# The first group's stacked query and key rows fetched in two parts by column block, each with waits of its own

## The chip, the cores and the metric

The kernel runs on one core of one Trainium2 chip. The metric is device time in microseconds (us) of one execution. The core has TensorE (matrix products, PE in the profile), VectorE (DVE), ScalarE (ACT), GpSimd (POOL) and SyncE (SP, which here only issues transfers), each with an instruction stream that runs in order. They meet through semaphores.

## The reference, cut to what matters

Four residual layers on a tensor of 2 x 1024 tokens of 128 values: a memory attention, a mixture of experts, a second attention and a channel mix. The change lies in the second attention, which is full attention (no mask) with 16 heads of 8 values:

```python
query = qt_c + qt_r                 # low-rank projections, one of the two with a rotary factor
key = kt_c + kt_r
value = heads(ct_kv @ Wu_v_w + Wu_v_b)
attn = jnp.einsum('bhqd,bhkd->bhqk', query, key) / scale
attn = jax.nn.softmax(attn, axis=-1)
out = jnp.einsum('bhqk,bhkd->bhqd', attn, value)
...
x = x + _layernorm(_L1_attn_ref(_layernorm(x, axis=-1), ...), axis=-1)
```

## The kernel before, in words

All of this is in `second_attention`. Queries and keys are float32 values that are each split into three bfloat16 parts, so that a product of two of them is a sum of products of parts. The parts of all pairs are stacked as rows over the partitions: 8 values x 9 pairs give 72 rows, and one matmul over these rows gives the scores.

**Preparation.** The 2048 tokens are taken in four blocks of 512 columns (`NJ` is 4, index j; blocks 0 and 1 are the first batch element, 2 and 3 the second). For each block TensorE projects (`prepare_tensor`), VectorE adds the rotary terms and ScalarE, VectorE and GpSimd split queries and keys into three parts (`prepare_scalar`, `prepare_vector`, `prepare_gpsimd`). VectorE also does the normalisation of blocks 2 and 3 in between, with rows that GpSimd gathers by indirect transfers (L150). SP stores each block's parts to two DRAM tensors, `parts_q` and `parts_k` (L1610, three transfers of 128 KB for queries and three for keys), as soon as they are split; `parts_out[j % 2]` counts what has landed there.

**Stacking.** There are eight groups (`NG`) of one batch element and four heads. A group's rows are read back from DRAM with repetition: `stack` fetches `QS` (queries) and `KS` (keys) for the first products and for the scores (L1390, L1391), `stack_halves` fetches `QH` and `KH` (L1400, L1401), a second copy at partitions 64 to 127 whose keys are those of the second column block alone. Each is three transfers of 24 or 16 rows, so a group has twelve. `stacked` and `halved` count what has landed. SP issues the first group's twelve after the parts of blocks 0 and 1 have landed, then the parts of blocks 2 and 3, then groups 1 and 2 (L1659 to L1671).

**The attention loop.** Each group is two units (`u`, 16 in all) of 512 queries, so unit 0 is group 0 with queries of column block 0, and unit 1 the same group with queries of column block 1. A unit has 16 row steps t, one for a head and 128 queries. `row_scores` (L1741, L1742) makes a step's scores against all 1024 keys in two matmuls that run side by side: L1741 on rows 0 to 63 against the keys of block 0 (QS, KS), L1742 on rows 64 to 127 against those of block 1 (QH, KH). VectorE takes the row maxima from them (L1868). Two such pairs of banks alternate, so a row step waits for the maximum two steps earlier. When a unit's 16 maxima are there, GpSimd splits them (L1689 to L1695), TensorE turns them (L1750), ScalarE copies them out (L1821) and GpSimd sends them into `QS` as three more rows (L1700). From step 24 on (`LEAD`) TensorE also makes the transposed scores with these rows (L1760), ScalarE their exponentials (L1828), and TensorE the weighted values (L1771).

What sets the order: every engine's stream is written out in Python, so it is fixed. TensorE runs the whole preparation before row step 0; it waits for a group's rows at the group's first row step, every 32 steps:

```python
if t % (2 * NS) == 0:
    pe.wait_ge(stacked[g % NQ], 16 * 6 * (g // NQ + 1))
    pe.wait_ge(halved[g % 2], 16 * 6 * (g // 2 + 1))
```

Of the kernel before, what the change touches and what calls it, by code (L numbers as in the profile page):

```python
# [29 lines left out]
NH1, DH1 = 16, 8  # L30
DC = 64
NB = 512
# [15 lines left out]
def offsets(pack):  # L48
    at, out = 0, {}
    for name, n in pack:  # L50
        out[name] = (at, n)
        at += n
    return out, at
# [14 lines left out]
def build(nc, packA, packB, packC, x_in, mem, out):  # L68
    offA, nA = offsets(PACK_A)
    offB, nB = offsets(PACK_B)  # L70
    offC, nC = offsets(PACK_C)
    ctx = ExitStack()
    with ctx:
        def sb(name, shape, dt=F32, c=ctx):
            return c.enter_context(nc.sbuf_tensor(name, shape, dt))

        def sem(name):
            return ctx.enter_context(nc.semaphore(name))

        WA = sb("WA", [P, nA])  # L80
        WB = sb("WB", [P, offB["WgT"][0]])
        WE = sb("WE", [P, E, 2 * I + 3 * D])
        held = [(offA, WA), (offB, WB)]

        def w(name):

            for off, t in held:
                if name in off:
                    a, n = off[name]
                    return t[:, a:a + n]  # L90

        ident = w("ident")
        idb = sb("idb", [P, P], BF16)
        X = sb("X", [P, TT, D])
        Y = sb("Y", [P, TT, D])
        stats, mv = sb("y_stats", [P, TT, 6]), sb("y_mv", [P, TT, 2])
        epsc = sb("epsc", [P, 1])
        ps = ctx.enter_context(nc.psum_tensor("ps", [P, 8, NB], F32))
        loaded_a, loaded_b, loaded_c, loaded_x = sem("loaded_a"), sem("loaded_b"), sem("loaded_c"), sem("loaded_x")

        y_summed, y_stats_done = sem("y_summed"), sem("y_stats_done")
        norm_sems = {n: sem("rn_" + n) for n in (*NORM_SEMS, "xn_scalar", "xn_vector")}

        def y_statistics(k):

            return RowStatistics(stats, mv, y_summed, y_stats_done, TT * k)

        def norm(number, c, banks, out=None, places=None):

            return ResidualNorm(nc, c, norm_sems, ident, ps, X, Y, y_statistics(number), epsc, number, banks, out, places)  # L110

        ATT = sb("ATT", [P, TT, D])
        zeros = sb("zeros", [P, D])
        chosen = Chosen(nc, sb, sem, WE)


        n0 = norm(0, ctx, (0, 1, 2, 3), places=(Y, ATT))
        n1 = norm(1, ctx, (7, 6, 0, 0), places=(Y, ATT))
        n2 = norm(2, ctx, (4, 5, 6, 7), places=(Y, ATT))
        first_layer(nc, sem, w, ident, idb, ps, X, Y, n0, epsc, WA, WB, packA, packB, x_in, mem,  # L120
                    loaded_a, loaded_b, loaded_x, WE, offB, zeros, chosen, loaded_c)
        WC = sb("WC", [P, nC])
        held.append((offC, WC))
        XNT = sb("XNT", [P, TOK])
        experts(nc, sem, w, ident, ps, XNT, Y, n0, n1, y_statistics(1), loaded_b, WE, WC, packC, loaded_c, chosen)
        second_attention(nc, sem, w, ident, idb, ps, XNT, Y, ATT, n1, n2, loaded_c, chosen)
        channel_mix(nc, sem, w, ident, ps, XNT, Y, n2, norm, y_statistics(3), out)


# [854 lines left out]
def wait(eng, sem, value):  # L984

    if isinstance(value, int) and value <= 0:
        return
    eng.wait_ge(sem, value)
# [367 lines left out]
                sp.wait_ge(y_stored[0], 16 * NT)  # L1356


def second_attention(nc, sem, w, ident, idb, ps, XNT, Y, ATT, n1, n2, loaded_c, chosen):

    NG = B * NH1 // 4
    NU = 2 * NG
# [2 lines left out]
    NP8 = 8 * DH1  # L1365
# [4 lines left out]
    with ExitStack() as c0:  # L1370
        def sb(name, shape, dt=F32):
            return c0.enter_context(nc.sbuf_tensor("sa_" + name, shape, dt))

        VA = sb("VA", [P, NG, KC, 4, DH1 + 1])
        XNR, ATT = ATT, ATT[:, :, :].rearrange("p (b q) (g f) -> p b q g f", b=B, g=4)

        parts_q = nc.dram_tensor("parts_q", [3, NG * DH1, 2, 4, NB], BF16, kind="Internal").ap()
        parts_k = nc.dram_tensor("parts_k", [3, NG * DH1, 2, 4, NB], BF16, kind="Internal").ap()
        QS, KS = sb("QS", [P, NQ, 2, 4, NB], BF16), sb("KS", [P, NQ, 2, 4, NB], BF16)
        QH, KH = sb("QH", [P, 2, 2, 4, NB], BF16), sb("KH", [P, 2, 4, NB], BF16)  # L1380
        rows_set, parts_out = sem("sa_rows_set"), (sem("sa_parts_out0"), sem("sa_parts_out1"))
        stacked, halved = [sem("sa_stacked%d" % n) for n in range(NQ)], [sem("sa_halved%d" % n) for n in range(2)]
        zeroed, vg_ready = sem("sm_zeroed"), sem("sm_vg_ready")

        def stack(sp, g):

            for i in range(3):
                rows = slice(3 * DH1 * i, 3 * DH1 * (i + 1))
                q_i = parts_q[i, DH1 * g:DH1 * (g + 1), :, :, :].unsqueeze(0).to_broadcast([3, DH1, 2, 4, NB])
                sp.dma_start(QS[rows, g % NQ, :, :, :].rearrange("r u h n -> r (u h n)"), q_i).then_inc(stacked[g % NQ], 16)  # L1390
                sp.dma_start(KS[rows, g % NQ, :, :, :].rearrange("r u h n -> r (u h n)"),  # L1391
                             parts_k[:, DH1 * g:DH1 * (g + 1), :, :, :]).then_inc(stacked[g % NQ], 16)

        def stack_halves(sp, g):

            for i in range(3):
                m = 3 if i < 2 else 2
                rows = slice(NP8 + 3 * DH1 * i, NP8 + DH1 * (3 * i + m))
                q_i = parts_q[i, DH1 * g:DH1 * (g + 1), :, :, :].unsqueeze(0).to_broadcast([m, DH1, 2, 4, NB])
                sp.dma_start(QH[rows, g % 2, :, :, :].rearrange("r u h n -> r (u h n)"), q_i).then_inc(halved[g % 2], 16)  # L1400
                sp.dma_start(KH[rows, g % 2, :, :].rearrange("r h n -> r (h n)"), parts_k[0:m, DH1 * g:DH1 * (g + 1), 1, :, :]  # L1401
                             ).then_inc(halved[g % 2], 16)

        NS = 16
# [198 lines left out]
        def prepare_sync(sp):  # L1603

            for j in range(NJ):
                b = j // 2
                for k, parts in enumerate((parts_q, parts_k)):
                    sp.wait_ge(split, 2 * j + k + 1)
                    for i in range(3):
                        sp.dma_start(parts[i, D // 4 * b:D // 4 * (b + 1), j % 2, :, :],  # L1610
                                     SPL[:, j % 2, k, i, :]).then_inc(parts_out[j % 2], 16)
                if j == 1:
                    sp.wait_ge(parts_out[0], 16 * 6)
                    sp.wait_ge(parts_out[1], 16 * 6)
                    sp.wait_ge(rows_set, 2)
                    stack(sp, 0)
                    stack_halves(sp, 0)

        PR = arena[:, 0:8 * NB].rearrange("p (c h n) -> p c h n", c=2, h=4)
        VG = arena[:, 8 * NB:12 * NB].rearrange("p (u c h d) -> p u c h d", u=2, c=KC, h=4)  # L1620
# [36 lines left out]
        with nc.Block() as block:  # L1657
            @block.sync
            def _(sp):  # L1659
                prepare_sync(sp)  # L1660
                sp.wait_ge(rows_set, 1 + NQ)
                stack(sp, 1)
                stack_halves(sp, 1)
                parts_landed(sp)
                stack(sp, 2)
                for g in range(2, NG):
                    sp.wait_ge(s_ready, 2 * NS * (g - 1))
                    if g >= NQ:
                        sp.wait_ge(ring_ready, place["key", 2 * (g - NQ) + 1, 31] + 1)
                        stack(sp, g)  # L1670
                    stack_halves(sp, g)  # L1671
# [56 lines left out]
            def _(pe):  # L1728
# [4 lines left out]
                def row_scores(t):  # L1733

                    u, h, qt = t // NS, t % NS // 4, t % 4
                    g, q = u // 2, slice(P * qt, P * (qt + 1))
                    if t % (2 * NS) == 0:
                        pe.wait_ge(stacked[g % NQ], 16 * 6 * (g // NQ + 1))
                        pe.wait_ge(halved[g % 2], 16 * 6 * (g // 2 + 1))
                    wait(pe, smax_done, t - 1)  # L1740
                    pe.matmul(ps[:, 2 * (t % 2), :], QS[0:NP8, g % NQ, u % 2, h, q], KS[0:NP8, g % NQ, 0, h, :], start=True, stop=True)  # L1741
                    pe.matmul(ps[:, 2 * (t % 2) + 1, :], QH[NP8:P, g % 2, u % 2, h, q], KH[NP8:P, g % 2, h, :],  # L1742
                              start=True, stop=True).then_inc(s_ready, 1)
# [420 lines left out]
```

## Time and profile before

| | us |
|---|---|
| median of three runs | 913.45 |
| their lowest and highest | 911.78, 918.84 |
| the profiled execution's own time | 909.56 |
| span of that execution in the trace | 907.4 |

The span is from the first to the last instruction in the trace; the 2.2 us between it and the execution's own time lie around it. In the trace, every row has a start in us from the span's beginning and a duration; a wait is told by the engine's idle time ahead of an instruction and by what released it. TensorE was busy for 84% of the span, VectorE for 65%, ScalarE for 57%, GpSimd for 19%.

### The profile page before, as it was taken

The page shows a single profiled execution, that of the slowest core. Times are in us where ns is not written, and L with a number is a line of the kernel's source. Part 1 is how long each engine was busy: PE and PEld are TensorE (multiplying, and loading weights), DVE is VectorE, ACT ScalarE, POOL GpSimd, SP SyncE. Part 2 cuts the span into 40 slices and gives each one's busy share as a digit, 9 for nine tenths or more (in the row PEclk, how much of TensorE's full clock was granted, in tenths as well). Part 3 has the DMA queues.
Part 4 walks back from the last instruction along what each step waited for, and adds up shares of the span by engine and source line. Part 5 has one row for each costly group of instructions (what it writes and reads, how often), then busy time and mean ns, then how long its engine had stood idle before and what let it go on. Part 6 is the DMA issues. An engine that isn't in the chain of part 4 may idle for free. (4 is left out here: it accounts for less than half of the span.)

```text
span 907.4 us, 15896 instructions
## 1 busy us (share of the span) xinstructions
PE 759.3 (84%) x5742; PEld 356.6 (39%) x5759; DVE 591.8 (65%) x1201; ACT 514.2 (57%) x1132; POOL 171.0 (19%) x262
## 2 busy tenths in 40 slices
PE   1899999979744899998644889999999999999554
PEld 0555555544322677764320223332232323332321
DVE  4456656652456233375948889898898989891386
ACT  1544434325432444463230578888888888889464
POOL 4012222210017601506450001110101101001010
PEclk9999999999955899999865799999999999999857
DMA  9600000000021431202232110101011111000001
GB/s 311 203 1 1 1 1 1 2 0 1 0 88 47 128 96 37 67 26 58 77 121 89 75 41 12 78 24 70 31 60 41 50 50 41 2 2 2 0 1 46
DMA packets 32028, 44.99 MB, mean 50 GB/s; under 512 B 3488, under 2 KB 26656, under 8 KB 30032
## 3 DMA queue, kind: packets, MB, share of 16 engines
q1 hardware_dynamic: 29248, 37.75, 12.0%
q0 software_dynamic: 2560, 4.41, 1.8%
q10 hardware_dynamic: 144, 1.81, 0.5%
q8 instruction: 48, 0.79, 0.3%
q14 instruction: 28, 0.23, 0.1%
HBM read 31.43 MB, written 12.32 MB: 48 GB/s over the span
## 5 line engine op out<-in xcount | busy, mean ns | idle before, releaser
L1868 DVE TENSOR_REDUCE sa_NM<-ps 128x1 f32<-128x1024 f32 x256 | 300.8, 1215 | 50.5 <-PE ps L1742 48.3
L1828 ACT ACTIVATE sa_arena<-ps 128x512 f32<-128x512 f32 x512 | 270.2, 599 | 51.6 <-PE ps L1760 49.8
L1760 PE MATMUL ps<-sa_QS,sa_KS 75*32 75x512 bf16 x2048 | 158.9, 386 | 11.7 <-DMA sa_QS<-sa_MT 9.3
L1771 PE MATMUL ps<-sa_arena 128*32 128x512 f32 x1024 | 133.4, 596 | 0.3 <-ACT sa_arena L1828 0.2
L1741 PE MATMUL ps<-sa_KS,sa_QS 64*128 64x512 bf16 x256 | 94.2, 407 | 26.2 <-DMA sa_KH<-parts_k 12.9
L1742 PE MATMUL ps<-sa_KH,sa_QH 64*128 64x512 bf16 x256 | 94.3, 407 | 0.0
L1760 PEld LDWEIGHTS ps<-sa_QS,sa_KS 75*32 75x32 bf16 x2048 | 43.8, 94 | 113.4 <-ACT sa_arena L1828 61.5
L1741 PEld LDWEIGHTS ps<-sa_KS,sa_QS 64*128 64x128 bf16 x256 | 22.1, 94 | 121.2 <-issue 66.0
L1307 DVE TENSOR_TENSOR ex_h<-ex_sg,ps 128x352 f32<-128x352 f32 x46 | 23.8, 518 | 67.0 <-ACT ex_sg L1175 60.9
L1689 POOL CAST sa_MP<-sa_NM 128x16 bf16<-128x16 f32 x16 | 3.1, 196 | 246.1 <-DVE sa_NM L1868 246.1
L344 PE MATMUL ps<-WA,ATT 128*128 128x128 f32 x48 | 15.2, 431 | 38.8 <-ACT ATT L300 31.5
L1175 ACT ACTIVATE ex_sg<-ps 128x352 f32<-128x352 f32 x46 | 21.3, 463 | 40.7 <-PE ps L1091 40.6
L1771 PEld LDWEIGHTS ps<-sa_arena 128*32 128x32 f32 x1024 | 31.1, 111 | 25.6 <-issue 4.6
L715 ACT ACTIVATE Th<-ps 128x512 f32<-128x512 f32 x17 | 10.1, 597 | 54.4 <-remote 54.4
L1107 PE MATMUL ps<-WE,ex_hT 128*128 (+1 forms) x276 | 38.9, 277 | 0.7 <-DVE ex_ys L1312 0.6
L1090 PE MATMUL ps<-WE,ex_xT 128*128 x92 | 36.6, 481 | 0.7 <-ACT ex_xT L1170 0.5
L1215 POOL DMA_INDIRECT sorted_x<-ATT,ex_POS x32 | 31.3, 977 | 26.5 <-DVE ex_POS L1276 17.1
L1091 PE MATMUL ps<-WE,ex_xT 128*128 x92 | 36.0, 474 | 0.0
L1107 PEld LDWEIGHTS ps<-WE,ex_hT 128*128 128x128 f32 (+1 forms) x276 | 34.4, 191 | 1.4 <-issue 1.1
L811 POOL TENSOR_TENSOR errsum<-errsum,err 128x128 f32<-128x128 f32 x17 | 13.1, 769 | 111.7 <-DVE err L787 111.7
L722 ACT ACTIVATE Pm<-ps,nbias 128x192 f32<-128x192 f32 x68 | 27.6, 425 | 1.4 <-DVE nbias L761 1.4
L813 POOL TENSOR_TENSOR dzsum<-dzsum,dz 128x512 f32<-128x512 f32 x17 | 21.5, 1263 | 32.1 <-DVE dz L802 32.1
(290 smaller groups left out, 1249.6 us busy)
## 6 DMA issues: line engine op xcount, KB each, us to landing
sa_QS<-parts_q SPq DMA_DIRECT2D x24, 192.0 KB
sa_KS<-parts_k SPq DMA_DIRECT2D x24, 192.0 KB
sa_QH<-parts_q SPq DMA_DIRECT2D x16, 192.0 KB
sorted_x<-zeros SPq DMA_DIRECT2D x2, 1472.0 KB, 11.2
sorted_y<-ex_ys SPq DMA_DIRECT2D x46, 64.0 KB
WE<-pack_b SPq DMA_DIRECT2D x2, 1408.0 KB, 8.5
WC<-pack_c SPq DMA_DIRECT2D x1, 1924.5 KB, 7.3
WA<-pack_a ACTq DMA_DIRECT2D x1, 1766.0 KB, 7.1
```

The source lines that it names most:

```text
L722: act.activation(Pm[:, h, :], ps[:, SB[h // 2], KW * (h % 2):KW * (h % 2 + 1)], ACT.Exp, bias=nbias[:, h:h + 1], scale=SCALE, accum_out=ro ...
L1090: pe.matmul(ps[:, n % 2, 0:I], xT[:, n % 2, :], WE[:, e, 0:I].rearrange("p o i -> p (o i)"), start=True, stop=True)
L1091: pe.matmul(ps[:, 2 + n % 2, 0:I], xT[:, n % 2, :], WE[:, e, I:2 * I].rearrange("p o i -> p (o i)"), start=True, stop=True).then_inc(gu_re ...
L1107: ins = pe.matmul(ps[:, YB, 0:P], hT[0:r, n % 2, m, :], WE[0:r, e, 2 * I + D * m:2 * I + D * (m + 1)].rearrange("p o i -> p (o i)"), start ...
L1215: pool.indirect_dma_start(sorted_x[b], bass.IndirectOffsetOnAxis(POS[:, b, c:c + 1], 0), n0.XN[:, HT * b + c // TOPK, :], None).then_inc(s ...
L1307: dve.tensor_tensor(h[:, n % 2, 0:I], sg[:, n % 2, :], ps[:, 2 + n % 2, 0:I], ALU.mult).then_inc(h_ready, 1)
L1741: pe.matmul(ps[:, 2 * (t % 2), :], QS[0:NP8, g % NQ, u % 2, h, q], KS[0:NP8, g % NQ, 0, h, :], start=True, stop=True)
L1742: pe.matmul(ps[:, 2 * (t % 2) + 1, :], QH[NP8:P, g % 2, u % 2, h, q], KH[NP8:P, g % 2, h, :], start=True, stop=True).then_inc(s_ready, 1)
L1760: ins = pe.matmul(ps[32 * c:32 * (c + 1), bank(n), :], KS[0:KR, g % NQ, kc // 4, h, k:k + 32], QS[0:KR, g % NQ, u % 2, h, :], start=True, ...
L1771: ins = pe.matmul(ps[32 * h:32 * (h + 1), PV, :], VG[:, (u // 2) % 2, kc, h, :], PR[:, kc % 2, h, :], start=(kc == 0), stop=(kc == KC - 1) ...
L1828: act.activation(PR[:, kc % 2, h, :], ps[:, bank(n), :], ACT.Exp, scale=SCALE).then_inc(ring_used, 1)
L1868: dve.tensor_reduce(NM[:, v % 2, x:x + 1], ps[:, 2 * (t % 2):2 * (t % 2) + 2, :].rearrange("p b n -> p (b n)"), AX.X, ALU.max, negate=True ...
```

## The change

The first group's twelve transfers become 21. `stack_first(sp, 0)` issues nine as soon as the parts of block 0 have landed, ahead of the parts of block 1: `QS`, `KS` and `QH` for column block 0 alone (rows of 2048 values in place of 4096). When the parts of block 1 have landed, `half_keys_first` issues the three of `KH`, and `stack_first(sp, 1)` the other nine, for column block 1. The first nine and `KH` count on `first_rows`, which is the semaphore `loaded_x` of the input loads, at 96 by then; the other nine count on `stacked[0]` and `halved[0]`. TensorE waits for `first_rows` at row step 0, and for `stacked[0]` and `halved[0]` at row step 16, where unit 1 begins. All other groups are fetched as before.

```diff
-        second_attention(nc, sem, w, ident, idb, ps, XNT, Y, ATT, n1, n2, loaded_c, chosen)
+        second_attention(nc, sem, w, ident, idb, ps, XNT, Y, ATT, n1, n2, loaded_c, chosen, loaded_x, 96)
...
+        def stack_first(sp, j):
+
+            sems = (first_rows, first_rows, first_rows) if j == 0 else (stacked[0], stacked[0], halved[0])
+            for i in range(3):
+                rows = slice(3 * DH1 * i, 3 * DH1 * (i + 1))
+                q_i = parts_q[i, 0:DH1, j, :, :].unsqueeze(0).to_broadcast([3, DH1, 4, NB])
+                sp.dma_start(QS[rows, 0, j, :, :].rearrange("r h n -> r (h n)"), q_i).then_inc(sems[0], 16)
+                sp.dma_start(KS[rows, 0, j, :, :].rearrange("r h n -> r (h n)"), parts_k[:, 0:DH1, j, :, :]).then_inc(sems[1], 16)
+            for i in range(3):
+                m = 3 if i < 2 else 2
+                rows = slice(NP8 + 3 * DH1 * i, NP8 + DH1 * (3 * i + m))
+                q_i = parts_q[i, 0:DH1, j, :, :].unsqueeze(0).to_broadcast([m, DH1, 4, NB])
+                sp.dma_start(QH[rows, 0, j, :, :].rearrange("r h n -> r (h n)"), q_i).then_inc(sems[2], 16)
+
+        def half_keys_first(sp):
+
+            for i in range(3):
+                m = 3 if i < 2 else 2
+                rows = slice(NP8 + 3 * DH1 * i, NP8 + DH1 * (3 * i + m))
+                sp.dma_start(KH[rows, 0, :, :].rearrange("r h n -> r (h n)"), parts_k[0:m, 0:DH1, 1, :, :]).then_inc(first_rows, 16)
...
+                if j == 0:
+                    sp.wait_ge(parts_out[0], 16 * 6)
+                    sp.wait_ge(rows_set, 2)
+                    stack_first(sp, 0)
                 if j == 1:
-                    sp.wait_ge(parts_out[0], 16 * 6)
                     sp.wait_ge(parts_out[1], 16 * 6)
-                    sp.wait_ge(rows_set, 2)
-                    stack(sp, 0)
-                    stack_halves(sp, 0)
+                    half_keys_first(sp)
+                    stack_first(sp, 1)
...
-                    if t % (2 * NS) == 0:
+                    if t == 0:
+                        pe.wait_ge(first_rows, first_base + 16 * 12)
+                    elif t == NS or (t % (2 * NS) == 0):
                         pe.wait_ge(stacked[g % NQ], 16 * 6 * (g // NQ + 1))
-                        pe.wait_ge(halved[g % 2], 16 * 6 * (g // 2 + 1))
+                        pe.wait_ge(halved[g % 2], 16 * (6 * (g // 2 + 1) - (3 if g % 2 == 0 else 0)))
```

On SP, between the parts of block 0 and those of block 2, this stood in a row before (L1610 stores parts, L1390 and L1391 fetch QS and KS, the L1400 that follows fetches QH; `sp_split` counts split parts, `24x1x4096` is 24 rows of 4096 values):

```order
L1610 DMA parts_q<-sa_arena 32x4x512 [waits sp_split]
L1610 DMA parts_q<-sa_arena 32x4x512 x2
L1610 DMA parts_k<-sa_arena 32x4x512 [waits sp_split]
L1610 DMA parts_k<-sa_arena 32x4x512 x2
L1390 DMA sa_QS<-parts_q 24x1x4096 [waits sa_rows_set,sa_parts_out1,sa_parts_out0]
L1391 DMA sa_KS<-parts_k 24x1x4096
L1390 DMA sa_QS<-parts_q 24x1x4096
L1391 DMA sa_KS<-parts_k 24x1x4096
L1390 DMA sa_QS<-parts_q 24x1x4096
L1391 DMA sa_KS<-parts_k 24x1x4096
L1400 DMA sa_QH<-parts_q 24x1x4096
L1401 DMA sa_KH<-parts_k 24x1x2048
```

These parts were those of block 1. On SP now, from the last fetch of queries for `QS` and keys for `KS` of column block 0 on (line numbers of the changed kernel: L1400, L1401 and L1406 are in `stack_first`, L1413 in `half_keys_first`, L1631 stores parts):

```order
L1400 DMA sa_QS<-parts_q 24x1x2048
L1401 DMA sa_KS<-parts_k 24x1x2048
L1406 DMA sa_QH<-parts_q 24x1x2048 x2
L1406 DMA sa_QH<-parts_q 16x1x2048
L1631 DMA parts_q<-sa_arena 32x4x512 [waits sp_split]
L1631 DMA parts_q<-sa_arena 32x4x512 x2
L1631 DMA parts_k<-sa_arena 32x4x512 [waits sp_split]
L1631 DMA parts_k<-sa_arena 32x4x512 x2
L1413 DMA sa_KH<-parts_k 24x1x2048 [waits sa_parts_out1]
L1413 DMA sa_KH<-parts_k 24x1x2048
L1413 DMA sa_KH<-parts_k 16x1x2048
L1400 DMA sa_QS<-parts_q 24x1x2048
```

Nine fetches moved ahead of block 1's parts, and the three of `KH` to the head of what follows these parts. On TensorE, the end of the preparation and the first row step, before:

```order
L1484 MATMUL ps<-WC,sa_arena 128x128
L1485 MATMUL ps<-WC,WA 128x128
L1741 MATMUL ps<-sa_KS,sa_QS 128x512 [waits sa_stacked0,sa_halved0,sp_q_read,sp_ct_ready]
L1742 MATMUL ps<-sa_KH,sa_QH 128x512
L1741 MATMUL ps<-sa_KS,sa_QS 128x512
```

And now, with L1766 and L1767 for L1741 and L1742:

```order
L1505 MATMUL ps<-WC,sa_arena 128x128
L1506 MATMUL ps<-WC,WA 128x128
L1766 MATMUL ps<-sa_KS,sa_QS 128x512 [waits loaded_x,sp_q_read,sp_ct_ready]
L1767 MATMUL ps<-sa_KH,sa_QH 128x512
L1766 MATMUL ps<-sa_KS,sa_QS 128x512
```

The order of the matmuls is as it was; the wait is another. Row step 16 on TensorE, which waited for the maxima alone, now reads:

```order
L1766 MATMUL ps<-sa_KS,sa_QS 128x512 [waits sm_smax_done,sa_halved0,sa_stacked0]
L1767 MATMUL ps<-sa_KH,sa_QH 128x512
L1766 MATMUL ps<-sa_KS,sa_QS 128x512 [waits sm_smax_done]
L1767 MATMUL ps<-sa_KH,sa_QH 128x512
L1775 MATMUL ps<-idb,sa_MP 48x128 [waits sm_mp_ready,sp_k_read]
```

It took over the two waits that stood at row step 0. VectorE, ScalarE and GpSimd have the same instructions and waits in the same order.

## Rows read from the trace of the kernel before

**Rows 1.** Waits from 425 to 520 us: us in total, times, longest.

```profile
DVE sa_NM L1868 <- PE ps L1742: 17.2, 4, 12.8
...
PE ps L1741 <- DMA sa_KH<-parts_k: 12.9, 1, 12.9
```

**Rows 2.** TensorE in order of time: start us, duration us, [idle before].

```profile
465.06 0.39 PE L1485 MATMUL ps<-WC,WA 128*128 128x128 f32 x2
478.39 0.58 PE L1741 MATMUL ps<-sa_KS,sa_QS 64*128 64x512 bf16 x1 [12.95 <-DMA sa_KH<-parts_k]
...
519.75 0.39 PE L1741 MATMUL ps<-sa_KS,sa_QS 64*128 64x512 bf16 x1
...
529.59 0.40 PE L1760 MATMUL ps<-sa_QS,sa_KS 75*32 75x512 bf16 x4 [2.19 <-DMA sa_QS<-sa_MT]
```

**Rows 3.** VectorE in order of time.

```profile
444.37 0.87 DVE L157 TENSOR_SCALAR WE<-WE,ex_w 128x128 f32<-128x128 f32 x4
...
464.87 1.42 DVE L1597 TENSOR_TENSOR sa_arena<-sa_arena,ATT 128x512 f32<-128x512 f32 x1
479.11 6.88 DVE L1868 TENSOR_REDUCE sa_NM<-ps 128x1 f32<-128x1024 f32 x6 [12.82 <-PE ps L1742]
```

**Rows 4.** SP's issues in order of time (durations are of the issue, not the transfer).

```profile
429.26 1.94 SPq L1610 DMA_DIRECT2D parts_k<-sa_arena  x3
443.70 1.81 SPq L1610 DMA_DIRECT2D parts_q<-sa_arena  x3
445.55 1.89 SPq L1610 DMA_DIRECT2D parts_k<-sa_arena  x3
449.03 0.88 SPq L1390 DMA_DIRECT2D sa_QS<-parts_q  x1
...
457.21 0.61 SPq L1401 DMA_DIRECT2D sa_KH<-parts_k  x1
461.13 4.56 SPq L1610 DMA_DIRECT2D parts_q<-sa_arena  x3
...
475.16 2.04 SPq L1610 DMA_DIRECT2D parts_k<-sa_arena  x3
477.25 0.75 SPq L1390 DMA_DIRECT2D sa_QS<-parts_q  x1
...
491.00 6.07 SPq L1390 DMA_DIRECT2D sa_QS<-parts_q  x1
```

**Rows 5.** Transfers issued from 451.5 to 460.5 us: count, KB of each.

```profile
sa_KS<-parts_k SPq DMA_DIRECT2D x2, 192.0 KB
sa_QH<-parts_q SPq DMA_DIRECT2D x2, 192.0 KB
...
sa_KH<-parts_k SPq DMA_DIRECT2D x2, 96.0 KB
sa_QH<-parts_q SPq DMA_DIRECT2D x1, 128.0 KB
sa_KH<-parts_k SPq DMA_DIRECT2D x1, 64.0 KB
```

**Rows 6.** Stretches: busy us (instructions) of PE, PEld, DVE, ACT, POOL; PEclk, DMA share, GB/s.

```profile
451.50:460.50 9.00, 7.32 (x12) 2.98 (x13) 7.92 (x14) 3.46 (x6) 2.83 (x3) 0.63 0.19 77
...
482.00:494.00 12.00, 6.25 (x24) 1.08 (x22) 12.00 (x12) 0.00 (x0) 0.00 (x0) 0.50 0.19 74
...
573.00:581.00 8.00, 7.92 (x92) 2.59 (x96) 7.08 (x7) 7.13 (x15) 0.00 (x0) 1.00 0.20 82
```

**Rows 7.** Transfers from 582 to 583.6 us, in a later group's fetch of KH.

```profile
DMA packets 28, 0.13 MB, mean 79 GB/s; under 512 B 3, under 2 KB 3, under 8 KB 22
```

**Rows 8.** GpSimd in order of time.

```profile
435.32 1.01 POOL L150 DMA_INDIRECT WE<-sorted_y,ex_POS  x1 [0.30 <-issue]
...
468.14 2.26 POOL L1443 TENSOR_TENSOR sa_arena<-WE,sa_arena 128x512 bf16<-128x512 f32 x2
```

**Rows 9.** GpSimd's sends of split maxima, L1700 (16 of 12 KB): time to landing.

```profile
DMA to landing us min/median/max: 2.2/3.1/6.2
```

More of the change, by code:

```diff
@@ L1356, in _, with second_attention @@
                 sp.wait_ge(y_stored[0], 16 * NT)
-def second_attention(nc, sem, w, ident, idb, ps, XNT, Y, ATT, n1, n2, loaded_c, chosen):
+def second_attention(nc, sem, w, ident, idb, ps, XNT, Y, ATT, n1, n2, loaded_c, chosen, first_rows, first_base):
     NG = B * NH1 // 4
```

## The prediction

> **What bounds the kernel now.** I read the waits around the start of the attention loop first, then each engine's instructions in order of time, then the transfers. The waits [rows 1] show two of 12.9 and 12.8 us, each once: TensorE in front of the first row step for a transfer of KH, VectorE behind it for TensorE. The reader should see that these are one hole, not two. TensorE ends its preparation at 465.06 + 0.39 = 465.45 and starts row step 0 at 478.39 [rows 2]; VectorE ends its own at 464.87 + 1.42 = 466.29 and takes the first maximum at 479.11 [rows 3]. All loop work hangs on these maxima and every later stage on the loop, so the hole lies on the path that sets the end. The loop starts paced by VectorE: six maxima in 6.88 us, 1.147 each, back to back, while the two matmuls of a step take about 0.6 beside each other.
>
> What fills the hole is the fetch of the first group. SP issues it from 449.03, once block 1's parts have landed, and its last transfer releases TensorE at 478.39 [rows 2, 4]: 29.36 us. By size [rows 5] (three of QS and three of KS at 192 KB, QH 192, 192 and 128, KH 96, 96 and 64) that is 1,920 KB, so **15.3 ns per KB**, or 2.45 us per transfer. Meanwhile the sixteen DMA engines were busy for 0.19 of the time, at 77 GB/s [rows 6]: these fetches run at a rate of their own, and only fewer bytes between the last block and row step 0 make them end earlier.
>
> **The change part by part.**
>
> *First nine.* Block 0's parts are issued by 429.26 + 1.94 = 431.20. Block 1's took from 447.44 (445.55 + 1.89) to 449.03 to land, 1.6 us [rows 4], so SP can start at about 433, where it was idle until 443.70. Nine issues at the spacing of the old twelve ((457.21 - 449.03) / 11 = 0.74) end at 439.7, so block 1's parts are not issued later: nothing for the issues. The bytes are 3 x 96 + 3 x 96 + 96 + 96 + 64 = 832 KB; at 15.3 ns, 12.7 us, landed by 446.
>
> *Is a row of half the length as cheap per byte?* While a later group's KH went, with rows of 4 KB in most of the packets, the rate was 79 GB/s; in a stretch before it, mostly rows of 8 KB, it was 82 [rows 6, 7]. So bytes decide, and I take 15.3 ns per KB. The other end is the price per transfer, 2.45 us whatever its size: 22 us, landed by 455.
>
> The Trainium skill speaks against cutting transfers up ("DMA: Bandwidth & Descriptors", "Rules for kernel authors": coalesce small transfers; below 64 KB one pays mostly overhead); its fit for transfers issued by GpSimd has about 2.0 us fixed for each (same page, "Anatomy of one DMA"). As an estimate from that, nine transfers more would cost 18 us if nothing hid the fixed part; without that the sum below stands. By the two rates just named the trace does not bear this out for transfers that are queued behind each other.
>
> *Block 1's parts and KH.* These parts, issued by 447.44, share the queue with the first nine. By bytes they are hardly held up and land near 450; by the price per transfer they wait until 455 and land near 457. KH follows: 256 KB, 3.9 us, so 454; by the other price three times 2.45 after 457, so 464.6. Both ends are before 465.45. So row step 0 no longer waits for a transfer: **late next is the preparation itself**, TensorE until 465.45 and VectorE until 466.29. The first maximum comes 0.72 us behind TensorE's start today, which would be 466.2; VectorE is free just after, so it starts at 466.4 instead of 479.11. The term is **12.7 us**.
>
> *Second nine, and the new wait at row step 16.* TensorE waits there, in order, with all its loop work behind it, and VectorE, GpSimd and ScalarE behind that. The step comes 16 x 1.147 = 18.4 us after the start, 484.8. The rows are issued by about 459, before SP's next work at 461.13 [rows 4], and land at 454 + 12.7 = 467; by the other price at 464.6 + 22 = 487, a stall of 2. I take none.
>
> *Blocks 2 and 3, and group 1.* With the first group in its queue, SP took 4.56 us for three transfers at 461.13 and got through block 3's parts only at 477.20 [rows 4]. GpSimd's last split part is done at 470.40 [rows 8], so with an emptier queue (most of the first group is through by then) group 1's fetch can start near 472.5 instead of 477.25. Its rows are needed at row step 32, 519.75 now [rows 2] and 507.05 after a shift of 12.7. At the first group's 29.4 us they land at 501.9, in time by 5; with SP no earlier, at 506.6, in time by 0.5; if what is still ahead of them in the queue costs 3 to 4 us more (nearest row: the 4.56 us at 461.13), at 510, a stall of 3.
>
> *What only keeps its place.* GpSimd's gathers for block 3 are issued until 436.33 [rows 8] and now run beside the first nine; VectorE uses them at 444.37 without a wait [rows 3]. GpSimd's small sends beside such fetches took up to 6.2 us to land, against 3.1 in the middle [rows 9]: 442.5 at worst, hidden. The sends of the first maxima meet group 1's and 2's fetches as they do now; TensorE's 2.19 us for the second [rows 2] may become 0 or 4, so plus or minus 2. TensorE's clock, granted at 0.50 in the first row steps though TensorE was busy for half of the time [rows 6], may fall a little later without the idle hole; VectorE sets the pace there, so I count nothing.
>
> **Sum.** 12.7 us. The profiled execution took 909.56, of which the span is 907.4 and 2.2 lie around it; it would become 896.9. It ran 3.9 below the median of the three runs shown, so against that median of 913.45 the forecast is **900.7**.
>
> **The rivals.**
>
> *Group 1 becomes the wait.* Row step 32 comes 12.7 earlier, but its rows come only as much earlier as SP does. A stall of 3 to 3.5 leaves a gain of 9.2 to 9.7: 904. For it: the margin of 0.5 if SP gains nothing; group 2's fetch and the sends compete. Against it: the first group's bytes are gone from the queue some ten us sooner.
>
> *The preparation is held up.* If several gathers in a row each wait out a transfer of the first nine (2.45 each, four or five of them), VectorE waits at 444.37 for some 4 us, and the whole preparation with it: a gain of 8.7, 905. Against it: all but the last were issued before 435.32.
>
> *Slower: SP is stuck in its own queue.* With many fetches outstanding SP spent 6.07 us on one issue at 491.00 [rows 4]. If it must wait out a fetch at each of the 21 issues (2.45 each in place of 0.74), block 1's parts leave at 433 + 22 = 455 in place of 443.70, KH and the second nine take until about 490, and the parts of blocks 2 and 3 follow only then (twelve issues of some 0.65, 7.8 us), so group 1 starts at 498 and lands at 527, 7.5 us after the 519.75 of today: 921. It makes the kernel slower from the point where group 1's fetch starts after 519.75 - 29.4 = 490.3, 13 us later than now. Against it: the old twelve were issued 0.74 apart with as many in flight, and the new ones carry half the bytes. The 18 us that the Trainium skill's figure gives for nine more transfers, on top of 472.5, would bring group 1 to 490.5, just there; the same two rates speak against it.
>
> *It doesn't do what it says.* Row step 0 needs KH, whose keys come from block 1, and so still waits for the last block of its batch element. If these few transfers, last in the same queue, land no earlier than 475, the gain is below 3.5: 911. Both prices above say 464.6 at the latest.
>
> **How the numbers follow.** The forecast has 0.75, group 1's wait 0.12, the held-up preparation 0.05, no effect 0.04, slower 0.04. For the range: 896.9 and 900.7 are the two bases, the sends take 2 off the lower one, and the upper end goes past both weaker gains (904, 905) with the 2 of the sends: 895 to 907.5. One per cent of 913.45 is 9.1 us, about what a measurement of this kernel tells from no change; that line is 904.3, so group 1's wait lies on it and the held-up preparation beyond it. Faster by over 1%: 0.79; within 1%: 0.18; slower by over 1%: 0.03.
>
> **What would show each step.** In the changed profile, L1766's first row should start near 465.5 with no transfer as releaser and VectorE's first maximum near 466.4; SP's nine fetches from 433 to 440 and block 1's parts still at 443.70; no idle time at the first matmul of row step 16; group 1's first fetch near 472.5, and row step 32 near 507 with no wait for a transfer. VectorE's L157 near 444.4 unmoved shows the gathers hidden. I am wrong if KH lands after 466, if TensorE waits at step 16 or 32, or if the 12.7 us come back in the loop, where this forecast has every later stage moved as one.

## The result, and the profile after

| | median (lowest to highest) | runs |
|---|---|---|
| before | 915.87 us (911.78 to 919.18) | 6 |
| changed | 903.7 us (898.82 to 907.04) | 6 |

The ratio is 0.9884, with a 95% interval of 0.9856 to 0.9912. The medians are 12.2 us apart; the ratio says 10.6. The profiled execution of the changed kernel took 907.04 us, its span is 905.0. It is the slowest of its six, and only 2.4 us shorter than the span of before (907.4), so its stages are compared one by one below.

The waits from 425 to 520 us in the changed kernel (us in total, times, longest):

```profile
POOL sa_MP L1712 <- DVE sa_NM L1893: 31.5, 2, 20.2
PEld ps L1766 <- DVE sa_NM L1893: 22.8, 24, 2.1
ACT sa_MT L1846 <- PE ps L1775: 16.7, 1, 16.7
...
PE ps L1766 <- DVE sa_NM L1893: 12.4, 21, 1.6
...
DVE sa_NM L1893 <- PE ps L1767: 5.0, 5, 2.1
```

The two single waits of [rows 1] are gone. TensorE's row steps (L1766) now wait for VectorE alone, 21 short times; VectorE's longest wait for TensorE is 2.1 us. Of the waits for transfers, only those of the sends are left (L1785, below).

TensorE in order of time, as in [rows 2]; 487.56 is row step 16 and 511.43 row step 32:

```profile
469.09 0.39 PE L1506 MATMUL ps<-WC,WA 128*128 128x128 f32 x2
469.41 0.39 PE L1766 MATMUL ps<-sa_KS,sa_QS 64*128 64x512 bf16 x1
...
487.56 0.58 PE L1766 MATMUL ps<-sa_KS,sa_QS 64*128 64x512 bf16 x1 [0.61 <-DVE sa_NM L1893]
...
511.43 0.39 PE L1766 MATMUL ps<-sa_KS,sa_QS 64*128 64x512 bf16 x1
```

Row step 0 follows the last matmul of the preparation at once, row step 16 waits for a maximum and for no transfer, and row step 32 does not wait. VectorE, as in [rows 3]:

```profile
448.73 0.87 DVE L157 TENSOR_SCALAR WE<-WE,ex_w 128x128 f32<-128x128 f32 x4
...
468.90 1.42 DVE L1618 TENSOR_TENSOR sa_arena<-sa_arena,ATT 128x512 f32<-128x512 f32 x1
470.35 10.27 DVE L1893 TENSOR_REDUCE sa_NM<-ps 128x1 f32<-128x1024 f32 x9
```

The preparation ends at 470.32, and the first maximum starts 0.03 us later, where 12.82 lay between before. L157 still has no wait ahead of it.

SP's issues, as in [rows 4]; the groups between are left out:

```profile
432.06 1.91 SPq L1631 DMA_DIRECT2D parts_k<-sa_arena  x3
436.41 0.88 SPq L1400 DMA_DIRECT2D sa_QS<-parts_q  x1
...
441.02 2.08 SPq L1406 DMA_DIRECT2D sa_QH<-parts_q  x3
448.05 1.86 SPq L1631 DMA_DIRECT2D parts_q<-sa_arena  x3
...
453.39 2.19 SPq L1413 DMA_DIRECT2D sa_KH<-parts_k  x3
455.62 0.69 SPq L1400 DMA_DIRECT2D sa_QS<-parts_q  x1
...
459.96 2.07 SPq L1406 DMA_DIRECT2D sa_QH<-parts_q  x3
465.95 1.85 SPq L1631 DMA_DIRECT2D parts_q<-sa_arena  x3
469.80 1.88 SPq L1631 DMA_DIRECT2D parts_k<-sa_arena  x3
473.35 1.81 SPq L1631 DMA_DIRECT2D parts_q<-sa_arena  x3
475.21 1.89 SPq L1631 DMA_DIRECT2D parts_k<-sa_arena  x3
477.14 0.74 SPq L1390 DMA_DIRECT2D sa_QS<-parts_q  x1
```

The first nine go out from 436.41 to 443.10, with five idle us before block 1's parts. The three parts that took 4.56 us at 461.13 before take 1.85 at 465.95: SP's queue is no longer full there. Group 1's fetch starts 477.14 - 470.32 = 6.8 us behind the end of the preparation, where it was 477.25 - 466.29 = 11.0.

**Where the gap went in this execution.** The maxima as one group (ns of the shortest, median and longest; start of the first and the last) in before, in the changed kernel, and in the changed kernel's first further measurement, which is told of below and called "again":

```profile
L1868 DVE TENSOR_REDUCE sa_NM<-ps x256: 1159/1215/1226, 479.1 to 817.4; 128x1 f32<-128x1024 f32 x128
```

```profile
L1893 DVE TENSOR_REDUCE sa_NM<-ps x256: 1159/1215/1226, 470.4 to 814.4; 128x1 f32<-128x1024 f32 x128
```

```profile
L1893 DVE TENSOR_REDUCE sa_NM<-ps x256: 1159/1215/1226, 472.6 to 810.2; 128x1 f32<-128x1024 f32 x128
```

The loop starts 8.7 us earlier than before: the hole of 12.8 is gone, and the preparation ends 4.0 later (470.32 against 466.29). The loop itself takes 814.4 - 470.4 = 344.0 us where before took 338.3: 5.7 longer. With 0.6 behind the loop that gives the 2.4 us. The longer loop belongs to this one execution. The stretches 640 to 700 and 728 to 800 of the loop, with the columns of [rows 6], here

```profile
640.00:700.00 60.00, 57.00 (x619) 17.41 (x611) 51.26 (x47) 48.35 (x95) 6.13 (x19) 0.97 0.14 54
728.00:800.00 72.00, 69.67 (x746) 21.09 (x742) 61.59 (x56) 57.59 (x115) 7.89 (x25) 0.95 0.08 29
```

and in "again":

```profile
640.00:700.00 60.00, 57.13 (x643) 18.05 (x639) 52.81 (x49) 49.39 (x98) 6.12 (x19) 1.00 0.15 55
728.00:800.00 72.00, 70.19 (x788) 22.09 (x784) 64.89 (x60) 60.48 (x120) 7.41 (x22) 1.00 0.08 29
```

TensorE is as busy in both, but the clock granted to it is 0.97 and 0.95 of the 2.4 GHz level here and 1.00 there, so 24 matmuls fewer run in the first stretch and 42 fewer in the second. Before had 1.00 in both. In "again", with the same instructions, the loop takes 810.2 - 472.6 = 337.6 us, 0.7 less than before.

The later end of the preparation came back: it ended between 469.8 and 472.9 us in all eleven later profiles, variants included. Of before there is one profile, so nothing here shows where its other executions ended it. The preparation's length does not follow the early fetches. From its first VectorE operation to its last it took 47.4 to 47.5 us in six of the twelve profiles (before, one_wait, late_split, second_eighteen and both with the third group held back) and 48.9 to 50.2 in the other six (the four of the changed kernel, thirty-six and ballast); kernels with the same first nine are on both sides. The last section says what else the two sixes have in common.

### The profile page after: what moved, and what is told of

Same layout as the page of the kernel before. It is cut to its first block and busy times, and to the rows that moved or that the text cites. A ratio compares the mean times of both kernels' runs of the same rounds, so it can differ in the third digit from the quotient of the medians.

```text
span 905.0 us, 15922 instructions
## 1 busy us (share of the span) xinstructions
PE 770.1 (85%) x5759; PEld 359.2 (40%) x5759; DVE 593.8 (66%) x1201; ACT 514.6 (57%) x1132; POOL 171.4 (19%) x262
## 5 line engine op out<-in xcount | busy, mean ns | idle before, releaser
L1785 PE MATMUL ps<-sa_QS,sa_KS 75*32 75x512 bf16 x2048 | 162.1, 393 | 11.1 <-DMA sa_QS<-sa_MT 8.7
L1796 PE MATMUL ps<-sa_arena 128*32 128x512 f32 x1024 | 135.7, 606 | 0.3 <-ACT sa_arena L1853 0.2
L1766 PE MATMUL ps<-sa_KS,sa_QS 64*128 64x512 bf16 x256 | 94.7, 412 | 14.2 <-DVE sa_NM L1893 12.4
L1767 PE MATMUL ps<-sa_KH,sa_QH 64*128 64x512 bf16 x256 | 94.7, 412 | 0.0
L1785 PEld LDWEIGHTS ps<-sa_QS,sa_KS 75*32 75x32 bf16 x2048 | 44.3, 96 | 116.8 <-ACT sa_arena L1853 65.8
L1766 PEld LDWEIGHTS ps<-sa_KS,sa_QS 64*128 64x128 bf16 x256 | 21.7, 94 | 109.2 <-DVE sa_NM L1893 54.7
L811 POOL TENSOR_TENSOR errsum<-errsum,err 128x128 f32<-128x128 f32 x17 | 13.1, 769 | 111.5 <-DVE err L787 111.5
L813 POOL TENSOR_TENSOR dzsum<-dzsum,dz 128x512 f32<-128x512 f32 x17 | 21.5, 1263 | 32.1 <-DVE dz L802 32.1
```

Of the source, the lines that this page charges most:

```text
L1785: ins = pe.matmul(ps[32 * c:32 * (c + 1), bank(n), :], KS[0:KR, g % NQ, kc // 4, h, k:k + 32], QS[0:KR, g % NQ, u % 2, h, :], start=True, ...
L1796: ins = pe.matmul(ps[32 * h:32 * (h + 1), PV, :], VG[:, (u // 2) % 2, kc, h, :], PR[:, kc % 2, h, :], start=(kc == 0), stop=(kc == KC - 1) ...
```

## The experiments

**My theory**: the hole was bytes in the queue between the last block and row step 0; with nine of the 21 fetches gone early, 12.7 us come back, bounded by the preparation, and group 1's rows are just in time. **Rivals**: each transfer has a fixed price, so cutting costs; only one of the two parts of the change (the early issue, the second wait) does the work; and group 1's rows are already late in part.

**The changed kernel again**, unaltered, beside the first three variants.

> The changed kernel once more, unaltered, to see what of its first profile comes back. The forecast's theory (the hole in front of row step 0 is gone, everything else moves as one): a gain of 12.7 us, the first maximum some 4 us behind the last preparation matmul at most, row step 16 and 32 without a wait for a transfer. In the first profile the preparation itself ran 4 us later than before (2.8 us from TensorE at its lower clock around 418 us, 1.6 us from one VectorE instruction beside GpSimd's memset). If that is chance, this profile shows the preparation of VectorE ending near 466.3 again, or at least at another time; if the nine early fetches cause it, it ends near 470 again.

Measured: 900.81 us (899.29 to 902.8, 4 runs), before measured beside it 914.0 (13 runs); ratio 0.9829 (0.9773 to 0.9885), span 900.7. The hole is gone here as well (472.60 for the first maximum, directly behind an operation of 1.42 us from 471.15). So the longer loop of the first profile is not the change's.

**One wait for all** (early issue kept, second wait taken away):

```
-                    elif t == NS or (t % (2 * NS) == 0):
+                    if t % (2 * NS) == 0:
```

so that row step 0 waits for the second nine too.

> The changed transfers, but row step 0 waits for all 21 of the first group, as one wait. In the changed kernel's profile KH and the first nine had landed by 460.0 and the second nine by about 472 to 473, with the preparation ending at 470.3. Theory that the early issue of block 0's rows carries the gain: the wait at row step 0 ends at 472 to 474, so 2 to 4 us of the 12 are lost and the kernel is still 8 to 10 us faster than before. Rival, that the wait of its own for the second part carries it: most of the gain is lost, under 4 us left.

Measured: 903.55 us (901.34 to 905.95, 4 runs), ratio 0.9865 (0.9805 to 0.9925), 2.7 above "again". The waits from 425 to 520 us:

```profile
DVE sa_NM L1893 <- PE ps L1767: 7.7, 5, 3.5
...
PE ps L1766 <- DMA sa_QH<-parts_q: 3.6, 1, 3.6
```

TensorE waits 3.6 us, once, for queries of block 1, the last of the second nine. These therefore land 3.6 us behind the preparation. KH went ahead of them in the queue by 832 KB, which is 12.7 us at 15.3 ns per KB, or 10.9 at the 13.1 that the ballast below gives: by that it landed 7 to 9 us before it was needed. The second nine are wanted at row step 16, 487.56 - 469.41 = 18.2 us behind row step 0 in the changed kernel, so they have some 14 us in hand there. The early issue alone keeps 10.5 us of the gain (914.0 to 903.55); the second wait adds 2.7. The intervals of the two ratios overlap, so it is the wait of 3.6 us in the trace that shows this part.

**Late split** (second wait kept, early issue taken away): the fetches of block 0 wait for block 1's parts, as they did before, but KH follows them directly.

```
-                if j == 0:
+                if j == 1:
                     sp.wait_ge(parts_out[0], 16 * 6)
+                    sp.wait_ge(parts_out[1], 16 * 6)
                     sp.wait_ge(rows_set, 2)
                     stack_first(sp, 0)
-                if j == 1:
-                    sp.wait_ge(parts_out[1], 16 * 6)
                     half_keys_first(sp)
                     stack_first(sp, 1)
```

> All 21 fetches after block 1's parts, as before the change, in the order first nine, KH, second nine; the two waits as in the change. Bytes: 832 + 256 = 1088 KB at 15.3 ns per KB is 16.6 us from 449 to 453 on, so the first part lands at 466 to 470, about when the preparation ends: a gain of 10 to 12.7 us, and the early issue is worth 0 to 3 us. Rival, a price of 2.45 us per transfer: 12 of them take 29.4 us, the wait at row step 0 ends at 479 to 482 as before, no gain.

Measured: 906.85 us (904.79 to 910.98, 10 runs), ratio 0.9911 (0.9881 to 0.9941): a gain of about 7, where 10 to 12.7 were expected. The waits show one for KH at row step 0:

```profile
PE ps L1765 <- DMA sa_KH<-parts_k: 3.1, 1, 3.1
```

That is the upper end of what was expected. The first part, KH included, is 1,088 KB and took 474.08 - 454.53 = 19.6 us, 18 ns per KB and not 15.3; in one_wait the last 1,088 KB took 472.92 - 454.49 = 18.4. From 460 to 470 us the queue moved 78 GB/s, which is 13.1 ns per KB of 1,024 bytes. As an estimate from these and the 29.36 us for 1,920 KB [rows 2, 4], a fetch costs some 4 to 5 us once and 13 ns per KB, so 15.3 is too cheap for a smaller fetch. A price of 2.45 us for each of these twelve would be 29.4. What I had not expected is on SP, behind the 21 fetches:

```profile
454.53 0.88 SPq L1400 DMA_DIRECT2D sa_QS<-parts_q  x1
...
470.58 5.01 SPq L1631 DMA_DIRECT2D parts_q<-sa_arena  x3
...
484.81 0.74 SPq L1390 DMA_DIRECT2D sa_QS<-parts_q  x1
```

With 21 fetches issued in a row SP spends 5.01 us on three parts, and group 1's fetch starts at 484.81. TensorE then reaches row step 32 too early:

```profile
518.63 0.58 PE L1765 MATMUL ps<-sa_KS,sa_QS 64*128 64x512 bf16 x1 [3.65 <-issue]
```

The profile names no releaser. VectorE was idle for 3.96 us meanwhile, so no maximum was missing:

```profile
519.28 2.35 DVE L1892 TENSOR_REDUCE sa_NM<-ps 128x1 f32<-128x1024 f32 x2 [3.96 <-PE ps L1766]
```

What else this step waits for is group 1's fetch, begun 33.8 us earlier. So this is the rival "group 1 becomes the wait", brought about by a later start: 12.8 - 3.1 - 3.65, some 6 us, are left of the hole, near the 7 measured.

**The second nine as eighteen** of half the size, by heads (the counts in TensorE's waits raised to match):

```
+        HALVES = ([slice(0, 4)], [slice(0, 2), slice(2, 4)])
...
+                for hs in HALVES[j]:
+                    sp.dma_start(QS[rows, 0, j, hs, :].rearrange("r h n -> r (h n)"), q_i[:, :, hs, :]).then_inc(sems[0], 16)
```

and so for KS and QH.

> The change with its second nine fetches cut once more, each into two of 48 KB (rows of 2 KB): 18. If bytes decide, the second part lands at most 1 to 2 us later than in the change, far ahead of row step 16 (margin there some 15 us), and what is left is SP's issue: nine more of 0.72 us, 6.5 us, so the parts of blocks 2 and 3 and group 1 start up to 4 us later, which takes up group 1's margin of some 4 us: 0 to 2 us slower than the change. If each transfer has a fixed price (2.45 us, or 1.3 for a half), the second part lands 11 to 22 us later, row step 16 or 32 waits 5 to 10 us, and the kernel is 5 to 10 us slower than the change.

Measured: 900.47 us (898.84 to 902.02, 4 runs), ratio 0.9836 (0.9778 to 0.9894), against 900.81 of "again" beside it. Nine more transfers cost nothing that can be measured, and group 1's fetch starts at 477.67, 7.0 us behind the preparation's end at 470.71, as in the changed kernel (6.8). A price of 2 us or more for each transfer is excluded here: the eighteen are issued from 457.09 and would land after 493, and row step 16, at 487.95, waits for a maximum alone.

**As thirty-six** of 24 KB (16 for the shortest), `slice(h, h + 1) for h in range(4)`, beside "again2", the changed kernel unaltered.

> The changed kernel a third time, beside the three others of this call and for a narrower interval: by the forecast 12.7 us faster than before, by the first comparison (0.9884) 10.6. The maxima of unit 1 and 2 take 22 to 24 us each.

> The change with its second nine fetches cut into four each: 36 of 24 KB (rows of 1 KB), the same bytes. Cut in two they cost nothing. Theory that only SP's issue time counts (0.72 us each, 26 us in all, and SP then comes late to the parts of blocks 2 and 3 and to group 1): SP ends these issues near 485, the parts 8 us later, group 1 starts at 491 to 494 in place of 477 and lands 29 to 30 us later, at 520 to 524, against 511 to 514 where row step 32 wants it: a wait of 7 to 12 us for a transfer there, and about as much slower than the change, so the gain over before is nearly gone. It is the forecast's slower rival (group 1's start past 490), brought about by force. Rival, bytes alone with SP's issues hidden: no slower than the change, no wait at row step 32.

Measured: again2 901.88 us (899.24 to 902.98, 5 runs; before 915.87, 17 runs), ratio 0.9841 (0.9816 to 0.9865). Thirty-six: 910.1 us (908.31 to 912.05, 7 runs), ratio 0.9946 (0.9924 to 0.9967), 8.2 above again2. SP and then TensorE:

```profile
472.98 8.35 SPq L1410 DMA_DIRECT2D sa_QH<-parts_q  x12
481.38 1.85 SPq L1635 DMA_DIRECT2D parts_q<-sa_arena  x3
...
489.07 0.75 SPq L1390 DMA_DIRECT2D sa_QS<-parts_q  x1
```

```profile
487.58 0.58 PE L1770 MATMUL ps<-sa_KS,sa_QS 64*128 64x512 bf16 x1 [0.61 <-DVE sa_NM L1897]
...
518.54 0.58 PE L1770 MATMUL ps<-sa_KS,sa_QS 64*128 64x512 bf16 x1 [6.93 <-issue]
```

Row step 16, at 487.58, had no wait for a transfer: all 36, issued from 455.66 to 481.33, had landed by then. That is at most 0.89 us for each on average, and their issues alone are 0.72 apart. The price is SP's time for the issues, and it can be followed step by step. An issue takes 0.72 us ((459.24 - 455.62) / 5 in the changed kernel); 27 more are 19.5. SP was idle there between 462.03 and 465.95, 467.80 and 469.80, and 471.68 and 473.35, 7.6 together. The rest, 11.9, is what group 1's fetch moves: 489.07 - 477.14 = 11.93. At the first group's 29.4 us its rows land at 518.5; row step 32 starts at 518.54, with VectorE idle for 7.49 us up to 519.19. It is the place where the prediction put the rival that makes the kernel slower, with its turning point at a start of 490.3. With 489.07 this variant is still 0.5% faster than before.

**Ballast**: nine more copies of block 0's size (832 KB) behind the first nine, into buffers that are not yet in use; TensorE's row step 0 waits for them too, and SP for all of them ahead of group 1's fetch.

```
                     stack_first(sp, 0)
+                    ballast(sp)
...
+                sp.wait_ge(first_rows, first_base + 16 * 21)
...
-                        pe.wait_ge(first_rows, first_base + 16 * 12)
+                        pe.wait_ge(first_rows, first_base + 16 * 21)
```

> The change with nine more fetches of the same sizes (832 KB, copies of block 0's rows into places that group 1 and 2 fill later) right behind the first nine, ahead of block 1's parts; row step 0 waits for them too. Bytes at the rate of these queues (15.3 ns per KB with the latency, 13 to 14 without): KH lands 11 to 13 us later than in the change, where it had 9.4 us in hand, so row step 0 waits 2 to 4 us for a transfer; the second nine come 12 us later with 16 in hand: no wait; group 1 a few us late at row step 32: 0 to 3. In all 2 to 7 us slower than the change. At 2.45 us for each transfer KH lands 22 us later, row step 0 waits 12 us, and the whole gain is lost.

Measured: 905.74 us (902.36 to 913.31, 9 runs), ratio 0.99 (0.9871 to 0.9929), 3.9 above again2. TensorE:

```profile
471.15 0.37 PE L1781 MATMUL ps<-sa_KS,sa_QS 64*128 64x512 bf16 x1 [2.30 <-DMA sa_KH<-parts_k]
...
513.50 0.37 PE L1781 MATMUL ps<-sa_KS,sa_QS 64*128 64x512 bf16 x1 [1.56 <-issue]
```

and SP's issue of KH:

```profile
464.51 2.18 SPq L1426 DMA_DIRECT2D sa_KH<-parts_k  x3
```

KH had 7 to 9 us in hand and is now 2.3 late. SP's rows show the delay itself. From the first of the early nine to KH it takes 464.51 - 436.61 = 27.9 us here and 453.39 - 436.41 = 17.0 in the changed kernel: 10.9 more for 832 KB, which is 13.1 ns per KB, or 1.2 us for each of the nine, half of 2.45. Together with 1.56 at row step 32 these waits are 3.9 us, the loss measured.

**Hold the third group** back, so that the sends of the first two units' split maxima meet fewer fetches:

```
+                sp.wait_ge(rows_in[1], 16)
                 stack(sp, 2)
```

> The change, with group 2's QS and KS fetched only after the second unit's maxima have been sent (SP waits for that send before them). In the change's profile they run on the same DMA engines while GpSimd's sends of the first and second unit's maxima go, and TensorE waits 0.5 and 1.5 us for these sends. If this contention is what makes units 1 and 2 longer (23.4 and 23.6 us against 20.7 to 22 later), the waits shrink and the kernel is 1 to 3 us faster than the change; group 2's rows, wanted at row step 64 near 556, land near 550. If the sends are not the limit, or if group 2 comes late, the same or up to 5 us slower.

Measured: 900.12 us (898.21 to 900.83, 4 runs), ratio 0.9831 (0.9803 to 0.9858): 1.8 below again2. The waits for the sends from 425 to 540 us, in again2 and then here:

```profile
PE ps L1785 <- DMA sa_QS<-sa_MT: 2.0, 2, 1.2
```

```profile
PE ps L1786 <- DMA sa_QS<-sa_MT: 0.3, 1, 0.3
```

They fall as meant. Since 1.8 is at the edge of what can be measured, both were run once more.

> The changed kernel once more, as the partner of the other run of this call: some 13 to 14 us faster than before by the two repeats (ratios 0.9829 and 0.9841), TensorE waiting some 2 us in all for GpSimd's sends, no wait for fetched rows at row steps 0, 16 and 32.

> Group 2's first six fetches held back until the second unit's maxima are sent, again, with more rounds. Its first run was 1.8 us below the change's of the same call, with the waits for the sends down from 2.0 to 0.3 us. If that is the cause: 1 to 2.5 us faster than the change of this call, unit 1 and 2 at 22.3 and 20.8 us. If it was chance: within 0.5 us of it.

Measured: again3 898.82 us (894.29 to 900.32, 6 runs; before 915.52, 11 runs), ratio 0.9808 (0.977 to 0.9845); held 901.16 us (899.63 to 904.0, 6 runs), ratio 0.9849 (0.9813 to 0.9884), now 2.3 above. The sign turned, so no gain is established. The waits fell again, to 0.3; from the first maximum to the last the held kernel takes 336.8 and 337.0 us, the changed one 337.5 and 337.1, so at most some 0.7 us is in it.

## Why the prediction was right

The forecast of 900.7 lies within 3 us of all four medians of the changed kernel (903.7, 900.81, 901.88, 898.82). Point by point:

- **The hole goes and the preparation is late next.** Right, in every profile of the changed kernel: 0.03 to 0.04 us between the preparation and the first maximum, where 12.82 were. The term of 12.7 us stands against medians 12.2, 13.2, 14.0 and 16.7 apart (10.6, 15.6, 14.6 and 17.6 by the ratios). It did not arrive at the times forecast, since the preparation ended between 470.3 and 472.9 instead of at 466.29, with an earlier stage 1.3 to 4.9 us later and the preparation up to 2.8 longer. So the first maximum moved by 6.2 to 8.8 us against the one profile of before, in none by 12.7: that the hole is gone is shown, that it is worth just 12.7 rests on the medians. The row of 412 to 424 us shows part of that: the granted clock was 0.57 in the changed kernel's profile and 0.86 in that of before, at the same busy time of TensorE:

```profile
412.00:424.00 12.00, 9.88 (x18) 4.64 (x19) 2.96 (x7) 1.77 (x3) 8.80 (x9) 0.57 0.15 38
```

```profile
412.00:424.00 12.00, 9.80 (x26) 5.06 (x27) 5.69 (x11) 1.79 (x4) 8.73 (x9) 0.86 0.13 37
```

- **Bytes, not transfers, set the price of a fetch.** Right in kind, the size a little off. The decision against 2.45 us per transfer is shown by the eighteen at no cost, by row step 16 of the thirty-six and by the ballast's 10.9 us for 832 KB. The 15.3 ns per KB was too cheap for a fetch by itself (18.4 and 19.6 us for 1,088 KB, where it gives 16.6); KH had enough in hand to hide this. The 2.0 us per transfer of the Trainium skill ("DMA: Bandwidth & Descriptors", section "Anatomy of one DMA"), a fit for transfers that GpSimd issues, from which an estimate gave 18 us for nine more, is not what these cost, which SP issues one behind another: nine more cost nothing that can be measured, 27 more came to 8.2, and those 8.2 are SP's issues, not the flight.
- **Block 1's parts not later, KH in time, row step 16 without a stall.** Right. SP is idle for five us ahead of block 1's parts; KH has 7 to 9 us in hand and the second nine some 14.
- **Group 1 just in time.** Right, by a margin of the size named. The change leaves 511.43 - 477.14 = 34.3 us for the fetch. It took 29.5 with 36 fetches ahead of it, 31.6 with the ballast and 33.8 in the late split, so 0.5 to 4.8 us are in hand; the forecast had 0.5 to 5. SP's gain was 4.2 us (11.0 to 6.8 behind the preparation); 4.8 was forecast. Its part was needed: without it the margin would have been 0.6 at best, and the three experiments that start this fetch later pay for it at row step 32.
- **Gathers hidden, sends plus or minus 2, clock nothing.** Right. L157 has no wait. TensorE's waits for the sends from 425 to 540 us went from 3.3 us in all to 1.6 to 2.0. The granted clock in the loop moved the one profiled execution by 5.7 us, but this did not come back in "again", again2 and again3 (337.6, 337.5 and 337.1 us against 338.3).
- **The slower rival.** SP was not stuck in its own queue at 21 issues as the change spaces them. The late split shows the condition in a mild form, 5.01 us for three issues, with all 21 in a row. Thirty-six fetches show what the rival put behind that: later parts, a later group 1, and row step 32 late by 6.93 us. But SP was not stuck there: it issued them 0.72 us apart, and came late by their number alone.

The three further measurements of the unaltered kernel gained 0.5 to 4 us more than the term by the medians, 1.9 to 4.9 by the ratios. In again3, for one, the span is 9.2 below that of before while the medians are 16.7 apart: the profiled execution of before (909.56) was 4 to 6 us faster than the median of its later runs. Up to 1.2 of the excess stands in the loop; for the rest no cause was found. Two sums of the prediction are a little off, without consequence: KH at the price per transfer comes to 457 + 7.35 = 464.4, not 464.6, and a gain of 3.5 us leaves 910, not 911.

## What to carry to other kernels

When a wait for the last of many fetches bounds a stage, ask which bytes could have been fetched before the last of their inputs was there, and send the part that is needed first ahead of the rest; each part then needs a wait of its own only where the part behind it is still under way. Price the cut by bytes in flight and by issues on the issuing engine, two separate sums: the second is free only while that engine has idle time before its next urgent fetch. And look for the consumer that moves forward with the gain: here group 1's rows, needed some 12 us sooner behind the preparation, were in time because the shorter queue also let SP start them earlier.

## What the runs showed of the hardware

- **Three of sixteen.** While these fetches ran, the DMA engines were busy for 0.19 on average (0.19 to 0.20) at 74 to 82 GB/s [rows 6], and for 0.20 at 74 GB/s in the changed kernel from 456 to 465 us. Three of sixteen would be 0.1875. The Trainium skill says in "DMA: Bandwidth & Descriptors" (section "Why a DMA increments its semaphore by 16 and not by 1") that a transfer is shared by as many engines, up to 16, as divide the slowest dimension of both its sides; 24 partitions and 3 blocks of rows would give 3. The shares agree with that. The stores of block 1's parts, 128 partitions to 32 rows, ran at 194 GB/s with a share of 0.57 in the changed kernel from 449.5 to 453.4 us; they go the other way, and no run changed this dimension of the fetches.
- **SP blocks behind its own fetches.** An issue takes 0.6 to 0.9 us while the queue is short. With 21 fetches of 1,920 KB in a row ahead, three issues took 5.01 us (late split), and 4.56 behind the twelve of the same bytes before [rows 4]; in the changed kernel, where the 21 are spread, 1.85. The number of fetches does not do it: in the thirty-six SP issued 39 in a row, 1,088 KB, at 0.72 us each, and the next three took 1.85.
- **VectorE beside GpSimd's memset.** One group of VectorE operations (L271) that otherwise takes 1.11 us for four took 2.97, beside two memsets of GpSimd. VectorE's two groups, and then GpSimd's memsets:

```profile
437.47 2.97 DVE L271 TENSOR_SCALAR ATT<-Y,r_rstd,r_shift 128x128 f32<-128x128 f32 x4
...
455.58 1.11 DVE L271 TENSOR_SCALAR ATT<-Y,r_rstd,r_shift 128x128 f32<-128x128 f32 x4
```

```profile
436.58 3.71 POOL L1450 MEMSET sa_KS<- 32x2048 f32 x2
```

  In "again" the four took 4.15 from 440.49, beside a memset from 440.84; where they were done ahead of it (439.57 + 1.12, memset from 441.24, in hold_third) they took 1.12. All twelve profiles divide like this. In the six with the longer preparation the four meet the memsets, take 2.96 to 4.16 us and end 0.08 to 0.15 behind them; in the other six they take 1.12. From this group's start to the preparation's end it is 32.1 to 32.9 us in the first six and 31.6 in the others, so the meeting is worth 0.5 to 1.3 us of the preparation. The rest of the up to 2.8 lies ahead of the group, and goes with a granted clock of 0.50 to 0.66 from 420 to 424 us in these six, 0.73 to 1.00 in the others (0.50 is the 1.2 GHz level, 1.00 the 2.4). What decides which executions have it is not shown. The Trainium skill ("SBUF — State Buffer", section "Who interferes with whom") says that a VectorE operation in a two-port mode, which this kind (tensor_scalar) can enter, contends with GpSimd: whichever issues first has a shared pair of ports for its whole instruction, and the other is kept out. These rows agree, though none shows the mode, and no run moved the memset on purpose.
